# Four tiles of the shared feed-forward on either side of the routed experts, with one ordered list for the tail and token loads on ScalarE's queue

## The edit

Four tiles instead of six have their shared part ahead of the experts (`E_PRE`), four instead of two behind; of these, tile 4's down product goes to bank 7 and VectorE adds it (`add_shared`), and those of tiles 5, 6 and 7 start the sums that TensorE makes (`PE_TILES`). The results are read back in the order 0 to 7. The two ordered lists of the tail become one, `TAIL_ORDER`, whose entries name their tile; "ids" and "eid" now stand soon after the last tile's slots, ahead of the last shared results. Token loads of the groups from 4 on are issued by ScalarE, behind its copy of the group four before, instead of by SyncE. TensorE's `a_v` gets a wait that the new order needs.

```diff
@@ -81,19 +81,18 @@
          ("s", 0), ("x", 9.5), ("a", 3), ("s", 1), ("x", 10), ("c", 2), ("x", 11), ("b", 4), ("s", 2), ("a", 4),
          ("x", 12.5), ("b", 5), ("s", 3), ("a", 4.5), ("b", 6), ("a", 4.6), ("x", 12), ("x", 14), ("b", 6.5),
          ("x", 13), ("x", 15), ("a", 4.7), ("b", 7), ("a", 5), ("x", 16), ("b", 7.5), ("b", 9), ("x", 17), ("a", 6)]
-LAST_ORDER = [("y", 18), ("a", 0), ("c", 1), ("b", 1), ("b", 2), ("a", 0.5), ("a", 1), ("b", 3), ("a", 2), ("a", 3), ("c", 2), ("g", 0),
-              ("g", 1), ("u", 0), ("b", 4), ("b", 5), ("b", 6), ("a", 4), ("a", 4.5), ("g", 2), ("a", 4.6), ("u", 1),
-              ("f", 0), ("h", 0), ("f", 1), ("a", 4.7), ("a", 5), ("b", 6.5), ("h", 1), ("b", 7), ("b", 7.5),
-              ("d", 0), ("r", 0), ("a", 6), ("b", 9), ("f", 2)]
-END_ORDER = [("c", 1), ("b", 1), ("g", 3), ("b", 2), ("f", 3), ("u", 2), ("b", 3), ("c", 2), ("g", 4), ("b", 4), ("d", 1), ("b", 5),
-             ("h", 2), ("f", 4), ("r", 1), ("b", 6), ("u", 3), ("b", 6.5), ("b", 7), ("g", 5), ("h", 3), ("b", 7.5),
-             ("d", 2), ("f", 5), ("b", 9), ("r", 2), ("u", 4), ("h", 4), ("u", 5), ("h", 5), ("d", 3), ("d", 4),
-             ("r", 3), ("r", 4), ("w", 0), ("d", 5), ("r", 5), ("ids", 0), ("eid", 0), ("w", 1)]
-E_PRE = 6
-
-PE_TILES = (6, 7, 5)
-RES_ORDER = (0, 6, 1, 7, 2, 3, 5, 4)
-TAIL_STEPS = ("g", "u", "f", "h", "d", "r", "ids", "eid", "w")
+TAIL_ORDER = [("y", 18, 7), ("b", 1, 6), ("a", 0, 7), ("u", 0), ("a", 0.5, 7), ("c", 1, 5), ("a", 1, 7), ("b", 2, 6),
+              ("a", 2, 7), ("a", 3, 7), ("g", 0), ("b", 3, 6), ("a", 4, 7), ("b", 4, 6), ("b", 5, 6), ("a", 4.5, 7),
+              ("g", 1), ("a", 4.7, 7), ("a", 4.6, 7), ("b", 6, 6), ("a", 5, 7), ("c", 2, 5), ("f", 0), ("b", 6.5, 6),
+              ("b", 7, 6), ("f", 1), ("b", 7.5, 6), ("a", 6, 7), ("b", 1, 7), ("b", 9, 6), ("b", 2, 7), ("u", 1),
+              ("b", 3, 7), ("g", 2), ("h", 0), ("b", 4, 7), ("h", 1), ("b", 5, 7), ("u", 2), ("b", 6, 7), ("f", 2),
+              ("w", 0), ("b", 6.5, 7), ("d", 0), ("h", 2), ("b", 7, 7), ("b", 7.5, 7), ("u", 3), ("g", 3), ("f", 3),
+              ("r", 0), ("d", 1), ("b", 9, 7), ("r", 1), ("h", 3), ("d", 2), ("c", 1, 6), ("c", 2, 6), ("ids", 0),
+              ("r", 2), ("eid", 0), ("d", 3), ("r", 3), ("w", 1)]
+E_PRE = 4
+
+PE_TILES = (5, 6, 7)
+RES_ORDER = (0, 1, 2, 3, 4, 5, 6, 7)
 PICKS = 12
 WAVES = 12
 
@@ -327,11 +326,8 @@
 
         def interleave(steps, t_x, t_a, t_b, t_c):
             tiles = {"x": t_x, "y": t_a, "a": t_a, "b": t_b, "c": t_c}
-            for kind, what in (ORDER if t_x is not None else LAST_ORDER if t_a is not None else END_ORDER):
-                if kind in TAIL_STEPS:
-                    if kind in steps:
-                        steps[kind](what)
-                elif kind == "s":
+            for kind, what in ORDER:
+                if kind == "s":
                     if t_a is None and kind in steps and t_x == 0:
                         steps[kind](what)
                 elif tiles[kind] is not None and (kind, what) in steps:
@@ -343,8 +339,11 @@
             interleave(steps, 2, 1, 0, None)
             with eng.Fori(3, NT) as t:
                 interleave(steps, t, t - 1, t - 2, t - 3)
-            interleave(steps, None, NT - 1, NT - 2, NT - 3)
-            interleave(steps, None, None, NT - 1, NT - 2)
+            for kind, what, *tile in TAIL_ORDER:
+                if tile and (kind, what) in steps:
+                    steps[(kind, what)](*tile)
+                if not tile and kind in steps:
+                    steps[kind](what)
 
         def is_last(t):
             return isinstance(t, int) and t == NT - 1
@@ -388,6 +387,14 @@
 
             n = RES_ORDER.index(t)
             return sum(1 if a in PE_TILES else TOPK for a in RES_ORDER[:n + 1]) - 1
+
+
+        def load_tokens(eng, g):
+            k = g % QBUF
+            if g >= QBUF:
+                done(eng, "q_xT_pe", g - QBUF)
+            eng.dma_start(x_blk[k].rearrange("p (j d) -> p j d", j=QB),
+                          xs.rearrange("(g j p) d -> g p j d", j=QB, p=P)[g]).then_inc(ld_tok[k], 16)
 
 
         @block.sync
@@ -435,13 +442,6 @@
             with sp.Fori(3, NT) as t:
                 load_ctx(t)
 
-            def load_tokens(g):
-                k = g % QBUF
-                if g >= QBUF:
-                    done(sp, "q_xT_pe", g - QBUF)
-                sp.dma_start(x_blk[k].rearrange("p (j d) -> p j d", j=QB),
-                             xs.rearrange("(g j p) d -> g p j d", j=QB, p=P)[g]).then_inc(ld_tok[k], 16)
-
             def load_own(g):
                 k = g % WBUF
                 if g >= WBUF:
@@ -474,13 +474,11 @@
             load_own(5)
             sp.wait_ge(scattered, 16 * TOPK * NT)
             for g in range(QBUF):
-                load_tokens(g)
+                load_tokens(sp, g)
             sp.wait_ge(row_set, 16 * TOPK * NT)
             sp.dma_start(row_of[:, :], row_units).then_inc(ld_r, 16)
             sp.wait_ge(eid_ready, 1)
             for g in range(NQ):
-                if g + QBUF < NQ:
-                    load_tokens(g + QBUF)
                 if g + WBUF < NQ:
                     load_own(g + WBUF) if g + WBUF < NQ_OWN else load_more(g + WBUF)
 
@@ -1017,6 +1015,11 @@
                     v.scalar_tensor_tensor(x_sb[:, t, :], res_blk[t][:, j * D:(j + 1) * D], gate_j[:, j, t:t + 1],
                                            x_sb[:, t, :], ALU.mult, ALU.add).then_inc(S["combined"], 1)
 
+            def add_shared(t):
+                done(dve, "f_y_pe", t)
+                v.tensor_tensor(x_sb[:, t, :], x_sb[:, t, :], bank(7)[:, 0:D], ALU.add).then_inc(S["f_acc"], 1)
+                done(dve, "f_acc", t)
+
             def add_sum(t):
                 n = PE_TILES.index(t)
                 done(dve, "summed_pe", n)
@@ -1028,6 +1031,8 @@
                 if t in PE_TILES:
                     add_sum(t)
                 else:
+                    if t >= E_PRE:
+                        add_shared(t)
                     combine(t)
 
 
@@ -1180,6 +1185,8 @@
                 done(act, "q_xT_pe", g)
                 done(act, "q_up_pe", g - 1)
                 s.copy(xT_q.rearrange("p (a n) -> p a n", a=2), ps[:, 0:2, :]).then_inc(S["q_xT"], 1)
+                if g + QBUF < NQ:
+                    load_tokens(act, g + QBUF)
 
             def quad(g):
                 done(act, "q_up_pe", g)
@@ -1382,6 +1389,7 @@
                 last.then_inc(S["a_qk_pe"], 1)
 
             def a_v(t):
+                done(pe, "a_nT", t)
                 done(pe, "a_on", t - 1)
                 for c in range(DC):
                     last = m.matmul(bank(7)[:, 0:D], anT[:, c, :], w_qkvT[:, c, 2 * D:3 * D],
@@ -1581,11 +1589,15 @@
             for u in range(E_PRE, NT):
                 half_products(u, 0)
                 half_products(u, 1)
+                if u == E_PRE + 2:
+                    done(pe, "f_hid", E_PRE + 1)
+                    for n in range(4):
+                        last = m.matmul(bank(7)[:, 0:D], hidT[:, E_PRE // 2 % 2, n, 0:P], halves(shared)[2][:, n, :],
+                                        start=(n == 0), stop=(n == 3))
+                    last.then_inc(S["f_y_pe"], 1)
             _, _, down = halves(shared)
             for i, t in enumerate(PE_TILES):
-                if t < E_PRE:
-                    continue
-                done(pe, "f_hid", NT - 1)
+                done(pe, "f_hid", t | 1)
                 for n in range(4):
                     m.matmul(bank(4 + i)[:, 0:D], hidT[:, t // 2 % 2, n, t % 2 * P:(t % 2 + 1) * P], down[:, n, :],
                              start=(n == 0), stop=False)
```

## The computation

```python
x = x + xattn(layernorm(x), ctx, seg)       # latent attention, 16 heads, a band of 8 keys before seg
x = x + attn(layernorm(x))                  # 16 heads of 16, causal inside a sequence
f = layernorm(x)
logits = f @ router_w
scores = softmax(logits)
_, idx = top_k(logits + router_bias, 4)
top = take_along_axis(scores, idx); top = top / top.sum(-1)
comb = zeros((n, 64)).at[arange(n)[:, None], idx].set(top)
routed = einsum('ne,nef,efd->nd', comb, silu(f @ wg) * (f @ wu), wd)
shared = einsum('nsh,shd->nd', silu(f @ swg) * (f @ swu), swd)
x = x + routed + shared
```

## The kernel as it stood

| what | value |
|---|---|
| median of 3 runs | 467.75 us (465.82 to 472.32) |
| profiled execution, its own time | 470.23 us |
| its span in the profile | 468.5 us |
| granted TensorE clock, mean | 0.97 of full speed |
| PE busy / DVE / ACT / POOL | 410.8 / 286.5 / 152.4 / 185.3 us |
| moved by the transfer queues | 67.27 MB, mean 144 GB/s |

### Its profile

The page is one execution under the profiler, slowest core; times in us unless marked ns, Lnnn a source line. Parts: engine busy times, 40 slices in busy tenths (PEclk is TensorE's granted clock), DMA queues, the critical chain, the costliest instruction groups (busy, mean ns, idle before and its releaser), DMA issues.

```text
span 468.5 us, 11221 instructions
## 1 busy us (share of the span) xinstructions
PE 410.8 (88%) x4287; PEld 348.4 (74%) x4287; DVE 286.5 (61%) x804; ACT 152.4 (33%) x291; POOL 185.3 (40%) x245
## 2 busy tenths in 40 slices
PE   4989989999999999999999988879589767789773
PEld 3857879798798898897987977757378656568552
DVE  1284564698697697787886961747576543345227
ACT  2124343443362453535434515311033222222000
POOL 5911020202623604605506337052604765657720
PEclk9999999999999999999999999899969999999799
DMA  8934970001101002017001755062535999960057
GB/s 262 349 73 188 395 297 24 2 1 33 40 0 57 11 1 67 0 61 275 0 0 45 226 176 183 0 226 88 159 114 178 379 374 376 377 232 26 2 184 264
DMA packets 45394, 67.27 MB, mean 144 GB/s; under 512 B 7993, under 2 KB 39881, under 8 KB 44336
## 3 DMA queue, kind: packets, MB, share of 16 engines
q1 hardware_dynamic: 38848, 57.88, 36.0%
q0 software_dynamic: 5632, 8.43, 5.2%
q10 hardware_dynamic: 880, 0.50, 0.4%
HBM read 48.63 MB, written 22.07 MB: 151 GB/s over the span
## 4 chain that ended last, share of the span: by engine, by line
PE 54%; issue 11%; SPq 9%; POOL 9%; DMA 8%; DVE 5%; ACT 3%; ACTq 1%; POOLq 0%; DVEq 0%
PE ps L1203 10%; SPq L461 6%; PE ps L1347 6%; PE ps L1325 5%; PE ps L1364 5%; PE ps L1425 3%; POOL token_results L649 3%; PE ps L1299 3%; PE ps L1289 3%; PE ps L1480 3%; PE ps L1403 2%; PE ps L1470 2%; PE ps L1380 2%; DMA extra<-expert_tokens 2%; DMA is_all<-token_results 2%
## 5 line engine op out<-in xcount | busy, mean ns | idle before, releaser
L588 POOL TENSOR_TENSOR rstd<-rstd,half_neg 128x1 f32<-128x1 f32 x8 | 4.5, 558 | 123.7 <-DVE rstd L696 123.7
L649 POOL DMA_INDIRECT token_results<-is_all,row_u x32 | 31.6, 988 | 32.5 <-DVE is_all L996 24.5
L1470 PE MATMUL ps<-xT,big 128*128 128x256 f32 x128 | 34.3, 430 | 1.7 <-DVE OT L996 1.7
L630 POOL DMA_INDIRECT row_of_slot<-row_now,slot_now x32 | 32.1, 1004 | 8.6 <-issue 8.5
L1470 PEld LDWEIGHTS ps<-xT,big 128*128 128x128 f32 x128 | 27.6, 219 | 6.5 <-issue 1.9
L1325 PE MATMUL ps<-early,queries 64*64 64x128 f32 x1024 | 31.6, 273 | 0.0
L621 POOL DMA_INDIRECT expert_tokens<-rn,slot_now x28 | 28.2, 1007 | 7.9 <-issue 7.9
L1097 ACT ACTIVATE pool_b<-pool_b 128x1024 f32<-128x1024 f32 x16 | 16.9, 1057 | 43.5 <-DVE pool_b L765 43.5
L762 DVE TENSOR_REDUCE x_max<-ps 128x8 f32<-128x1024 f32 x16 | 19.5, 1220 | 18.8 <-PE ps L1325 18.8
L1325 PEld LDWEIGHTS ps<-early,queries 64*64 64x64 f32 x1024 | 27.8, 133 | 3.6 <-issue 3.6
L1347 PEld LDWEIGHTS ps<-kv_nat,xpT 128*128 128x128 f32 x256 | 29.2, 192 | 1.5 <-issue 1.5
(11 more groups left out here) (271 smaller groups left out, 986.8 us busy)
## 6 DMA issues: line engine op xcount, KB each, us to landing
expert_tokens<-big SPq DMA_DIRECT2D x8, 1024.0 KB, 11.0
xpT<-expert_tokens SPq DMA_DIRECT2D x8, 512.0 KB, 8.3
big<-in_experts_dram SPq DMA_DIRECT2D x2, 1536.0 KB
big<-in_experts_dram SPq DMA_DIRECT2D x16, 192.0 KB
early<-in_ctx_dram SPq DMA_DIRECT2D x8, 256.0 KB, 2.8
big<-in_w_o_dram SPq DMA_DIRECT2D x1, 2048.0 KB
extra<-expert_tokens SPq DMA_DIRECT2D x4, 512.0 KB, 7.2
ON<-expert_tokens SPq DMA_DIRECT2D x4, 512.0 KB
```

Source lines behind the costliest of these rows:

```text
L630: g.indirect_dma_start(out=row_table, out_offset=bass.IndirectOffsetOnAxis(ap=slot_now[:, j:j + 1], axis=0), in_=row_now[:, j:j + 1], in_o ...
L649: g.indirect_dma_start(out=y_rows, out_offset=bass.IndirectOffsetOnAxis(ap=row_u[:, u:u + 1], axis=0), in_=y_blk[k][:, j * D:(j + 1) * D], ...
L1470: last = m.matmul(bank(2 * part + k)[:, 2 * P * n:2 * P * n + 2 * P], w[:, k, c, P * n:P * n + P], xT[:, c, 2 * v:2 * v + 2, :], start=(c ...
```

## Measured

Run time went down by 4.0%.

| | before | changed |
|---|---|---|
| median | 467.72 us (465.82 to 472.32, 4 runs) | 449.66 us (449.34 to 451.29, 4 runs) |
| profiled execution, its span | 470.23 us, 468.5 us | 449.64 us, 447.9 us |
| mean granted TensorE clock | 0.97 | 0.98 |

The ratio is 0.9599, with a 95% interval from 0.9533 to 0.9665: 4.0% faster. (The profiled execution of before lay 2.5 us above its median, so a comparison of the two spans shows 20.6 us where the medians show 18.1.)

What follows compares the result with a forecast made beforehand. It took two stretches to matter: the last two tiles' attention and routing, which gate the experts, and everything from the experts on. -10 - 8 + 6, or 12 us off 467.75, gave 456 us (447 to 465).

Steps and rivals of the forecast that it cites:

- Late tokens: Expert stage: token loads through ScalarE's queue come before they are needed, not queued behind weights; 5 to 10 us gained, 8 in the sum.
- The reservation: Expert stage: the token gain is less than 5 to 10 us if GpSimd's scatters, the next limit, bind.
- Start of the experts: Ahead of the experts: two tiles' shared work moved behind and expert numbers formed earlier let the experts start 10 us earlier.
- Behind the experts: After the experts: four tiles' products and three sums of 2 us do not fit wholly; 5 to 8 us lost, 6 in the sum.

## Afterwards

### Why the prediction was right, and where its terms were off

The forecast was 456 us (447 to 465) and faster; 449.66 us was measured. Its sum was 10 us from an earlier start of the experts, 8 us from tokens that no longer come late, and 6 us lost behind the experts. The two traces show 10.8, 10.4 and 0.6 us. The largest single cause is the token loads' move from SyncE's queue to ScalarE's: with it alone the kernel took 458.56 us against 469.67, 11.1 us less. The three terms together were 8.6 us short of the traces, and 2.5 us of that is the traced execution of the kernel before lying above its median; the rest is the 6 us by which the time came out below the forecast.

**Late tokens: right, and the largest single cause.** The claim was that token loads stood behind weight loads on SyncE's queue. Group 6, counted from 0, shows it. Before, its buffer came free when TensorE had turned the group four before it, at 352.9 us, but SyncE issued the load only at 365.79 us, behind weight loads, and the turn at 373.11 us waited 2.66 us for it:

```profile
351.69 1.23 PE L1203 MATMUL ps<-ident,xpT 128*128 128x128 f32 x8
...
354.92 4.52 SPq L461 DMA_DIRECT2D big<-in_experts_dram  x8
359.49 0.43 SPq L442 DMA_DIRECT2D xpT<-expert_tokens  x1
360.69 5.05 SPq L461 DMA_DIRECT2D big<-in_experts_dram  x8
365.79 0.46 SPq L442 DMA_DIRECT2D xpT<-expert_tokens  x1
...
373.11 1.23 PE L1203 MATMUL ps<-ident,xpT 128*128 128x128 f32 x8 [2.66 <-DMA xpT<-expert_tokens]
```

In the changed kernel's timeline the buffer came free at 342.1 us, ScalarE issued at 342.15, and the turn did not wait:

```profile
340.88 1.23 PE L1210 MATMUL ps<-ident,xpT 128*128 128x128 f32 x8
342.15 0.37 ACTq L396 DMA_DIRECT2D xpT<-expert_tokens  x1
...
359.57 1.23 PE L1210 MATMUL ps<-ident,xpT 128*128 128x128 f32 x8
```

The reason first given, weights ahead that wait for down products, is the smaller part of the delay. The waits of SyncE's queue in the kernel before, from 300 us on, have one such (waiter, what released it, total us, times, longest):

```profile
SPq L458 <- PE ps L1545: 8.4, 1, 8.4
```

It accounts for 2.0 of the 12.9 us from 352.9 to 365.79 us. Another 9.6 us went into issuing the weights of two groups, sixteen loads of 192 KB; the last 1.3 us lie between these. SyncE began the weights of a group every 6.3 us (six steps from 360.69 to 398.45 us), and between them it issued one load of tokens. TensorE's turns of groups 5 to 7 stood 7.4 and 6.9 us apart, and in the changed kernel, where the tokens do not pass through SyncE, 4.7 us. Even the shortest of SyncE's steps, 5.2 us, is longer than that. So the issuing itself set the pace, as far as these traces show. Single weight loads took 0.33 to 1.40 us to issue; why some took so long, no run shows. Nor did a run keep the tokens on SyncE's queue with their loads ahead of the weights, or with fewer and larger weight loads.

The transfers got no faster. Over 50 us of the expert stage they moved 373 GB/s before (360 to 410 us) and 378 GB/s in the changed kernel (350 to 400 us), and with the queue of the token loads changed alone a token load took a median of 10.1 us from issue to landing, against 7.7 us before in the same stretch (345 to 400 us). What changed is the order: that load of tokens was asked for as soon as its buffer was free instead of 12.9 us later, and the weights, which run up to eight groups ahead, gave way. Waits for weights on TensorE are 1.2 us at most. With this part alone undone the changed kernel took 461.23 us instead of 449.66.

The Trainium skill, "DMA: Bandwidth & Descriptors", section "Issuing engines are not separate DMA queues", says that transfers run on the same 16 engines whichever engine issues them, and that several issuers only save the time that the sequencer (the part of an engine that issues its instructions) takes to start a transfer, usually small beside the transfer itself. On the rate this trace agrees (373 and 378 GB/s). On the size it differs: the sequencer's time for what stood ahead was 9.6 us, against 7.7 us from issue to landing of a token load, and taking the token loads off that sequencer gave 11.1 us of 469.67.

The size was 8 in the sum and 10.4 us in the trace. The reservation, that GpSimd's scatters would be the next limit, is what sets it: they now follow one another every 1.29 us, 81.3 us from the first of 64 to the last, and the gain is all the waiting that was in them, no more.

**Start of the experts: right in size, and incomplete in its reasons.** 10 us were forecast, and the first token turn came 10.75 us earlier. The forecast had two reasons: two tiles' shared work, 11 us, moved away, and expert numbers that no longer wait for it. The moved tiles hold 6.4 of the 10.75 us. With them put back ahead of the experts in the changed kernel, all else kept, the first turn stood at 335.53 us instead of 329.16, the first scatter came 7.6 us later, and the kernel took 459.86 us instead of 449.66. The other 4.4 us came with the new list, and it does something that the forecast did not name: the last tile's tokens go into their slots sooner. The first of these scatters, before and in the changed kernel:

```profile
327.35 0.99 POOL L621 DMA_INDIRECT expert_tokens<-xn,slot_now  x1 [0.46 <-issue]
...
317.78 0.98 POOL L619 DMA_INDIRECT expert_tokens<-xn,slot_now  x1 [0.46 <-issue]
```

SyncE could therefore ask for the first tokens at 324.05 us instead of 333.59. Before, they landed at about 338.2 us, 4.6 us after that, so with the tokens as late as that the moved tiles could have brought the first turn forward by at most 1.7 us (an estimate from the two times). The list and the tiles were needed together, as far as these runs show; none moved the tiles under the old list. The list without the moved tiles gained no time over the queue alone (459.86 and 458.56 us).

Early expert numbers alone moved nothing: in the kernel before, with the numbers ready 11 us earlier and the last tile's norm ahead of a scatter on GpSimd, the first turn was at 340.75 us instead of 339.91, and the kernel took 468.8 us against 469.67. TensorE's wait now lay ahead of three shared down products, and these ran at half the clock (3.75 us instead of 1.96), so what the order gives at a full clock stays open. That the turn waited on the expert numbers in the trace of before was true, but they were only the last of several things that ended there: the shared work of the last tiles had to be done as well, and the tokens had to land. One trace gives such a time to about 2 us: with the queue alone changed, and so the same code ahead of the experts, the first turn stood at 338.03 us. By the medians, all that is not the queue is worth 8.4 us (461.23 against 469.67).

**Behind the experts: mis-sized.** 5 to 8 us were charged, since four tiles (22 us, up to 28 at a reduced clock) and three sums would not fit beside the last scatters. The measured charge is 0.6 us. The products took 22.55 us, with the granted clock at 0.83 from 410 to 420 us and 1.00 from there to 440 us. What the charge left out is the new order in which the results are read: the three tiles that TensorE sums now come last, so TensorE is needed later. Before, the first sum began 7.3 us after the last scatter's start (447.72 us); the 461.95 us that the forecast took for the start of the sums is the last of the three:

```profile
455.02 1.96 PE L1596 MATMUL ps<-both,logit 128*128 128x256 f32 x8 [2.21 <-DMA both<-token_results]
```

In the changed kernel the first sum began 13.2 us after the last scatter's start, with the token loads put back on SyncE 12.8 us, and with the queue alone changed, and so the old read order, 7.4 us. The products also began earlier, 12.3 us ahead of the last scatter's start instead of 9.5, because TensorE no longer waited for tokens; with the token loads put back the lead was 9.5 us again. From its last expert product to the first sum TensorE thus had 18.5 us before, 27.1 in the changed kernel, and 24.0 with the token loads put back. The four tiles' products, 22.55 and 20.96 us, fit into the last two, and TensorE still waited 2.90 and 1.34 us for results. They would not have fitted into the first. No run changed the read order alone, so its share is read from these times and not measured. What the end waits for is the read of 4 MB of results behind the last scatter, 8.2 us in the chain that ended last, and then the three sums.

### What to carry to other kernels

Put loads that gate the next step on a queue where nothing ahead of them waits, or takes long to issue: here the eight weight loads ahead of each load of tokens took SyncE 4.0 to 5.8 us. When the transfers are busy throughout, the order in which they are asked for decides, and the prefetch with the most slack should give way. Before work is hidden behind a stage, look for the wait at that stage's far end (here the read of the results) and count the idle time on both sides of it; the order in which results are read decides when the engine is needed again (7.3 or 13.2 us after the last scatter). A wait that ends last may only be the last of several: freeing it alone gave at most 0.8% here, since the engine had other work queued in front.

### What the runs showed of the hardware

TensorE's granted clock fell behind waits, and this moved whole steps: with the order alone changed, after 3.13 us of waiting the same down product took 3.75 us at a granted clock of 0.51 (1.2 GHz), against 1.96 us at 1.00 (2.4 GHz) in the kernel before. There a wait of 3.35 us came behind these products, and the first token turn, at 0.50, took 1.95 us instead of the 1.20 us it took with the order alone changed. GpSimd's indirect scatter of 128 rows of 1 KB kept one pace when back to back, 0.98 us and 0.30 us of issue, with transfers at 378 GB/s as well as at rest (0 GB/s from 410 to 420 us in the changed kernel). SyncE took 4.0 to 5.8 us to issue eight loads of 192 KB in the kernel before.
